# First expert stage: halves of two units added by GpSimd, and the users of one PSUM bank moved to the last of each four places

## The chip, the cores and the metric

The kernel runs on one core of a Trainium2 chip. The metric is device time in microseconds (us) for one execution of the whole program; less is better.

## What is computed

A decoder of two layers on x of 64 batches x 128 tokens x 128 channels. Each layer has a self-attention, a cross-attention and a feed-forward part with experts, each added to x. The change lies in the feed-forward part of the first layer alone (called f0 here):

```python
h = x @ Wm + bm                                   # x is layer-normed
t = h.reshape(bs * L_ * H, HD)                    # H = 8 heads of HD = 16 channels
w = jax.nn.softmax(t @ expert_emb, axis=-1)       # E = 16 experts
topw, topi = jax.lax.top_k(w, 2)
hmid = jax.nn.gelu(jnp.einsum('td,edi->tei', t, W1) + b1, approximate=False)
eo = jnp.einsum('tei,eio->teo', hmid, W2) + b2    # all 16 experts
sel = jnp.take_along_axis(eo, topi[:, :, None], axis=1)
out = (sel * topw[:, :, None]).sum(axis=1).reshape(bs, L_, d) @ Wo + bo
```

## The kernel before

Each engine has an instruction list written out by hand; semaphores order them against each other. The six parts of the decoder run one after the other. Stage f0 works in 16 steps of 4 batches (512 tokens, one free dimension of 512). Three steps are in flight: while step t is routed, the experts of M = t - 1 are computed, and the combination of O = t - 2 is finished.

A step has 32 places (`PAIRS`, the variable n in every engine's `step`). At each place TensorE runs one pair of first-layer products into two of the five `hid` banks (`first_layer`, tile f_hid), and ScalarE takes them through Gelu (f_act_out). Four places make a unit, so a step has 8 units: 4 rows of heads times 2 halves of the experts. The second layer of a unit (`second_layer`, tile f_exp, two PSUM banks g = 0 and 1) runs one unit later, at the second and third place of each four; VectorE weighs each of the two banks with the routing weights (`weigh`, f_prod <- f_exp, f_spread) at the third and fourth place. So unit 0 of M is weighed at places 6 and 7, unit 7 of M at places 2 and 3 of the next step. The product for bank g of unit u + 1 waits until bank g of unit u has been weighed.

The rest shares one PSUM bank, `misc`: transposes of the normed input, the projection h, the router's logits, the gathering of weighed products (`combine`, f_misc <- f_prod, f_gather), the output projection, and the transposes of the chosen weights. Each waits until VectorE has read what lay there before.

The routing of step t runs from the logits (`route_logits`) over some 20 VectorE operations to f_wT, the chosen weights transposed. SyncE stores f_wT to f_scratch in DRAM, waits for that, and issues 16 loads of 256 KB that spread it over the partitions (f_spread), 8 for each half of the units. The first half must have landed before unit 0 of that step is weighed, that is at place 6 of the next step; the second half is needed 16 places later.

## Time and profile before

| | us |
|---|---|
| three runs | 3198.48, 3213.16, 3176.91 (median 3198.48) |
| the profiled execution | 3188.25 |
| its span, first to last instruction | 3186.5 |
| from the first f_wT of stage f0 to its last | 834.4 to 1474.2 |

All rows are of the one profiled execution. PE is TensorE's matmuls, PEld its weight loads, DVE VectorE, ACT ScalarE, POOL GpSimd, SPq the queue that SyncE's transfers are issued from. In a timeline a row has start, duration, engine, line, operation, output <- inputs, shapes, how many were merged, and in brackets the engine's idle time before it with what ended it. One product of the kernel appears as two records where its inputs are plain f32 (f_exp x8 is one bank of one unit).

### The profile page before, as it was taken

The numbers are of one execution on the slowest core, as the hardware profiler recorded it, in microseconds if no ns is written. First come the engines' busy times: TensorE is split into PE (matmuls) and PEld (weight loads), VectorE is DVE, ScalarE is ACT, GpSimd is POOL, SyncE is SP. The second block draws the span as 40 slices with busy tenths as digits, with TensorE's granted clock in tenths as the row PEclk, the third lists the DMA queues.
The fourth block names the chain that finished last, engine by engine and source line by source line (L and its number), as shares of the span: only waits on it lengthen the run. The fifth ranks groups of instructions, "written<-read, shape, count | busy, mean of one in ns | idle before, by whom it ended". The sixth has DMA issues, their size and how long they took to land. (4 is left out here: it accounts for less than half of the span.)

```text
span 3186.5 us, 72961 instructions
## 1 busy us (share of the span) xinstructions
PE 2772.3 (87%) x21120; PEld 1643.3 (52%) x21120; DVE 2219.4 (70%) x5401; ACT 1738.0 (55%) x3579; POOL 1197.7 (38%) x2098
## 2 busy tenths in 40 slices
PE   4999799997599988889498888879999789999997
PEld 2555455554122222222255544535555478888886
DVE  4999777776776777775576666537777666666664
ACT  2444356665378888888265665546666433333332
POOL 4544466664101101010487777646666400000000
PEclk9999899999699999999698997779999889999998
DMA  4333356664466655565366777636666400000001
GB/s 97 79 73 76 69 97 100 98 97 70 79 133 129 124 116 117 117 122 123 34 83 67 75 76 67 66 48 101 97 96 100 94 1 1 0 0 0 0 0 53
DMA packets 254505, 237.21 MB, mean 74 GB/s; under 512 B 162381, under 2 KB 225359, under 8 KB 250035
## 3 DMA queue, kind: packets, MB, share of 16 engines
q1 hardware_dynamic: 200627, 176.03, 33.1%
q0 software_dynamic: 53760, 59.73, 12.2%
q8 instruction: 59, 0.97, 0.1%
q14 instruction: 59, 0.48, 0.1%
HBM read 84.65 MB, written 8.39 MB: 29 GB/s over the span
## 5 line engine op out<-in xcount | busy, mean ns | idle before, releaser
L1115 ACT ACTIVATE f_act_out<-f_hid 128x512 f32<-128x512 f32 x1024 | 530.2, 611 | 119.2 <-PE f_hid L1302 118.4
L689 DVE TENSOR_REDUCE c_negmax<-c_bank 128x4 f32<-128x480 f32 x512 | 334.9, 656 | 115.2 <-PE c_bank L856 108.5
L533 ACT ACTIVATE c_probs<-c_bank 120x512 f32<-120x512 f32 x512 | 297.2, 595 | 171.1 <-PE c_bank L868 170.6
L1508 ACT ACTIVATE f_silu<-f_bank 128x512 f32<-128x512 f32 x256 | 151.7, 598 | 350.7 <-PE f_bank L1635 350.5
L868 PE MATMUL a_bank<-stacks_q_blocks,stacks_k_stack 96*128 96x512 f32 (+1 forms) x512 | 280.1, 549 | 34.9 <-issue 14.4
L1170 DVE SCALAR_TENSOR_TENSOR f_prod<-f_exp,f_b,f_spread 128x512 f32<-128x512 f32 x256 | 187.1, 744 | 171.5 <-PE f_exp L1310 150.7
L1310 PE MATMUL f_exp<-f_act_out,f_w 128*32 128x512 f32 x2048 | 280.0, 619 | 8.3 <-DVE f_prod L1170 6.8
L294 POOL DMA_DIRECT2D stacks_q_blocks<-c_q_parts x512 | 278.7, 551 | 18.6 <-issue 14.6
L856 PE MATMUL c_bank<-stacks_k_blocks,stacks_q_hi 128*128 128x480 f32 x512 | 245.1, 480 | 45.0 <-DMA stacks_k_blocks<-c_k_parts 41.6
L1302 PE MATMUL f_hid<-f_h_stack,f_w 50*128 50x512 f32 x1024 | 236.0, 487 | 45.9 <-ACT f_act_out L1115 44.2
L1605 DVE TENSOR_TENSOR f_h<-f_bank,f_silu 128x512 f32<-128x512 f32 x256 | 174.1, 689 | 129.0 <-ACT f_silu L1508 72.8
L1302 PEld LDWEIGHTS f_hid<-f_h_stack,f_w 50*128 50x128 f32 x1024 | 92.1, 187 | 323.3 <-ACT f_act_out L1115 282.3
L1642 PEld LDWEIGHTS f_bank<-f_wd,f_h 128*128 128x128 f32 x2048 | 248.0, 191 | 9.9
L1642 PE MATMUL f_bank<-f_wd,f_h 128*128 128x128 f32 x2048 | 248.8, 275 | 0.0
L689 DVE TENSOR_REDUCE a_negmax<-a_bank 128x4 f32<-128x512 f32 x256 | 172.1, 680 | 104.5 <-PE a_bank L856 104.4
L868 PE MATMUL c_bank<-stacks_q_blocks,stacks_k_stack 97*120 97x512 f32 x512 | 227.5, 445 | 0.0
L880 PE MATMUL a_bank<-a_probs,a_v_ext 128*32 128x128 f32 x4096 | 223.3, 298 | 2.2 <-ACT a_probs L533 1.4
L301 POOL DMA_DIRECT2D stacks_q_blocks<-c_q_parts x256 | 138.4, 548 | 230.0 <-PE c_bank L868 220.8
L1467 POOL TENSOR_TENSOR x_sb<-x_sb,f_xn 128x512 f32 (+1 forms) x16 | 22.5, 1408 | 534.7 <-DVE f_xn L1533 523.7
L880 PE MATMUL c_bank<-c_probs,c_v_ext 120*32 120x128 f32 x4096 | 217.6, 285 | 0.6 <-ACT c_outT L471 0.5
L1633 PE MATMUL f_bank<-f_x_hi,f_w_hi 128*128 128x512 f32 x512 | 212.1, 414 | 0.0
L1634 PE MATMUL f_bank<-f_x_lo,f_w_hi 128*128 128x512 f32 x512 | 200.6, 392 | 0.0
(236 smaller groups left out, 5825.5 us busy)
## 6 DMA issues: line engine op xcount, KB each, us to landing
f_spread<-f_scratch SPq DMA_DIRECT2D x256, 256.0 KB, 8.3
stacks_q_blocks<-c_q_parts POOLq DMA_DIRECT2D x768, 32.0 KB, 3.8
stacks_k_stack<-c_k_parts SPq DMA_DIRECT2D x192, 120.0 KB
stacks_q_blocks<-a_q_parts SPq DMA_DIRECT2D x384, 32.0 KB
stacks_q_blocks<-a_q_parts POOLq DMA_DIRECT2D x384, 32.0 KB, 3.1
stacks_k_stack<-a_k_parts POOLq DMA_DIRECT2D x96, 128.0 KB, 4.0
f_h_stack<-f_h_parts SPq DMA_DIRECT2D x96, 128.0 KB, 13.8
stacks_q_hi<-c_q_parts SPq DMA_DIRECT2D x64, 128.0 KB
```

The costliest lines, as they stand in the source:

```text
L294: eng.dma_start(raw_words(q_blocks[s.ring][at:at + 8, j, :]), rows_of(q_parts, s.ring, 0, j)).then_inc(landed["stack"][eng.engine][s.ring] ...
L533: act.activation(probs[:keys, n, :], scoreT_ps[n % 2][:keys, :], ACT.Exp, scale=scale).then_inc(probs_ready, 1)
L689: dve.tensor_reduce(out=negmax[:, B.ring, :].rearrange("p (j q) -> p j q", j=4)[:, :, g * G + b], in_=score_ps[n % 2][:, 0:4 * keys].rearr ...
L856: pe.matmul(score_ps[n % 2][:, 0:4 * keys], head(q_hi[B.ring][:], g, b, SEQ), heads4(k_blocks[B.ring][:], g, b, keys), start=True, stop=Tr ...
L868: pe.matmul(scoreT_ps[n % 2][:keys, :], head(k_stack[C.ring][0:rows], g, b, keys), heads4(q_blocks[C.ring][0:rows], g, b, SEQ), start=True ...
L880: pe.matmul(out_ps[32 * j:32 * j + 32, g * SEQ:(g + 1) * SEQ], v_ext[:keys, s.ring, b, 4 * g + j, :], probs[:keys, n, j * SEQ:(j + 1) * SE ...
L1115: act.activation(act_out[:, k % 16, :], hid_ps[:, k % HID_BANKS, :], ACT.Gelu).then_inc(act_ready, 1)
L1302: pe.matmul(hid_ps[:, (2 * n + g) % HID_BANKS, :], w1[at:at + ROWS, 128 * c:128 * c + 128], h_stack[s.ring][at:at + ROWS, row, :], start=T ...
L1310: pe.matmul(exp_ps[32 * i:32 * i + 32, g, :], w2[:, 4 * half + i, :], act_out[:, (8 * u + 2 * i + g) % 16, :], start=True, stop=True, tile ...
L1633: pe.matmul(ps[:], w_hi[:, col:col + 128], x_h, start=True, stop=False)
L1634: pe.matmul(ps[:], w_hi[:, col:col + 128], x_l, start=False, stop=False)
L1642: last = pe.matmul(y_ps[e % 2][:, b * EMB:(b + 1) * EMB], h[:, 2 * (e % 2) + c, b * SEQ:(b + 1) * SEQ], wd[:, e, c, :], start=(c == 0), st ...
```

## The change

Within stage f0:

- GpSimd gets `add_halves`: for each pair of units (the two halves of the experts of one row of heads) and each g it adds the two weighed products in SBUF, eight additions of 128x512 in a step. `combine` then gathers only the sum, four products at two places of a step where there were four products at four places, and waits on the sums (`pair_sum`) instead of the weighed products. VectorE waits on `pair_sum` before it writes a place of f_prod again.
- All users of `misc` on TensorE stand at the last place of a four: 3, 7, 11, 15, 23, 27, 31 (before: 0, 4, 7, 13, 17, 20, 23, 26, 29). The projection h of a step moves from the end of the step before to place 3 of its own.
- The routing on VectorE and ScalarE moves with it, four places later: the logits are read at place 12 instead of 8, and f_wT is written at place 28 instead of 24. The weighing of the units stays where it was.

```diff
+                def add_halves(s, pair):
+                    even, odd = (2 * pair) % 4, (2 * pair + 1) % 4
+                    for g in range(2):
+                        pool.wait_ge(prod_ready, s.count(2 * UNITS, 4 * pair + 3 + g))
+                        pool.tensor_tensor(prod[:, odd, g, :], prod[:, even, g, :], prod[:, odd, g, :], ALU.add).then_inc(pair_sum, 1)
...
+                    M, O = t.back(1), t.back(2)
+                    if live(O):
+                        add_halves(O, 3)
+                    if live(t):
+                        pool.wait_ge(hhi_ready, t.count(1, 1))
...
+                    if live(M):
+                        add_halves(M, 0)
+                    if live(t):
+                        pool.wait_ge(tanh_ready, t.count(1, 1))
...
+                    if live(M):
+                        add_halves(M, 1)
+                    if live(t):
+                        pool.wait_ge(sum_ready, t.count(1, 1))
...
+                    if live(M):
+                        add_halves(M, 2)
...
-                        if n == 10 and live(t):
+                        if n == 14 and live(t):
                             act.wait_ge(shifted_ready, t.count(1, 1))
...
-                        need(dve, comb_mm, s.count(16, (8 if u >= 4 else 0) + (4 if u % 2 else 0) - 4))
+                        need(dve, pair_sum, s.count(8, 2 * (u // 2) - 2))
+                        if u % 2:
+                            need(dve, comb_mm, s.count(8, 4 if u >= 4 else 0))
...
+                        if n == 0 and live(t):
+                            take_lnT(t)
+                        if n == 4 and live(t):
+                            take_h(t)
...
-                        if n == 8 and live(t):
+                        if n == 12 and live(t):
                             choose_top(t)
                             key_first(t)
-                        if n == 12 and live(t):
+                        if n == 16 and live(t):
                             root_of(t)
                             mark_first(t)
...
-                def combine(s, part, half):
-                    pe.wait_ge(prod_ready, s.count(2 * UNITS, 8 * part + 2 * half + 6))
-                    for u in (4 * part + half, 4 * part + half + 2):
+                def combine(s, part):
+                    pe.wait_ge(pair_sum, s.count(8, 4 * part + 4))
+                    for pair in (2 * part, 2 * part + 1):
                         for g in range(2):
-                            j = unit_of(u)[0] + 4 * g
+                            j = unit_of(2 * pair)[0] + 4 * g
                             q = j // 2
-                            pe.matmul(misc[32 * q:32 * q + 32, :], gather[:, j % 2, :], prod[:, u % 4, g, :], start=(half == 0), stop=(half == 1),
+                            pe.matmul(misc[32 * q:32 * q + 32, :], gather[:, j % 2, :], prod[:, (2 * pair + 1) % 4, g, :], start=True, stop=True,
                                       tile_position=(0, 32 * q)).then_inc(comb_mm, 1)
...
-                        if n == 7 and live(t):
+                            combine(O, 1)
+                        if n == 11 and live(t):
                             route_logits(t, O)
```

TensorE about unit 0 of a step, before. `f_exp` is one bank of a unit's second layer, line 1319 the combination, line 1339 the logits; the f_exp rows are the second bank of unit 7, the two of unit 0 and the first of unit 1.

```order
L1310 MATMUL f_exp<-f_act_out,f_w 32x512 x4
L1302 MATMUL f_hid<-f_h_stack,f_w 128x512 x4
L1319 MATMUL f_misc<-f_prod,f_gather 32x512 x4
L1302 MATMUL f_hid<-f_h_stack,f_w 128x512 x2
L1310 MATMUL f_exp<-f_act_out,f_w 32x512 x4
L1302 MATMUL f_hid<-f_h_stack,f_w 128x512 x2
L1310 MATMUL f_exp<-f_act_out,f_w 32x512 x4
L1302 MATMUL f_hid<-f_h_stack,f_w 128x512 x2
L1339 MATMUL f_misc<-f_emb,f_hT 128x128 x4
L1302 MATMUL f_hid<-f_h_stack,f_w 128x512 x4
L1310 MATMUL f_exp<-f_act_out,f_w 32x512 x4
```

The same place in the changed kernel (line 1331 the combination, line 1351 the logits); the f_exp rows are the second bank of unit 0 and the two of unit 1.

```order
L1322 MATMUL f_exp<-f_act_out,f_w 32x512 x4
L1314 MATMUL f_hid<-f_h_stack,f_w 128x512 x2
L1331 MATMUL f_misc<-f_prod,f_gather 32x512 x4
L1314 MATMUL f_hid<-f_h_stack,f_w 128x512 x4
L1322 MATMUL f_exp<-f_act_out,f_w 32x512 x4
L1314 MATMUL f_hid<-f_h_stack,f_w 128x512 x2
L1322 MATMUL f_exp<-f_act_out,f_w 32x512 x4
L1314 MATMUL f_hid<-f_h_stack,f_w 128x512 x2
L1351 MATMUL f_misc<-f_emb,f_hT 128x128 x4
```

The logits stood between the second layers of units 0 and 1, and now stand behind both banks of unit 1.

VectorE from the marking of the chosen experts to f_wT (line 1278), before; line 1274 copies the first half of the combination, line 1170 weighs one bank.

```order
L1225 TENSOR_TENSOR f_second<-f_keyed,f_top 128x512
L1227 TENSOR_TENSOR f_chosen<-f_first,f_second 128x512
L1229 TENSOR_TENSOR f_chosen<-f_chosen,f_expd 128x512
L1274 COPY f_combA<-f_misc 128x512
L1170 SCALAR_TENSOR_TENSOR f_prod<-f_exp,f_b,f_spread 128x512 x2
L1138 TENSOR_SCALAR f_xn<-x_sb,f_mv,f_rstd 128x128 x4
L1278 COPY f_wT<-f_misc 128x512
```

The same place in the changed kernel (line 1292 writes f_wT, line 1284 copies the first half of the combination, line 1185 weighs).

```order
L1284 COPY f_combA<-f_misc 128x512
L1240 TENSOR_TENSOR f_second<-f_keyed,f_top 128x512
L1242 TENSOR_TENSOR f_chosen<-f_first,f_second 128x512
L1244 TENSOR_TENSOR f_chosen<-f_chosen,f_expd 128x512
L1151 TENSOR_SCALAR f_xn<-x_sb,f_mv,f_rstd 128x128 x4
L1185 SCALAR_TENSOR_TENSOR f_prod<-f_exp,f_b,f_spread 128x512 x2
L1292 COPY f_wT<-f_misc 128x512
```

The three operations that make f_chosen moved behind the copy of the combination, and two banks are weighed between the norm and f_wT.

VectorE from f_wT to the weighing of unit 0 of the step that it belongs to (the last row), before.

```order
L1278 COPY f_wT<-f_misc 128x512
L1170 SCALAR_TENSOR_TENSOR f_prod<-f_exp,f_b,f_spread 128x512 x2
L1175 COPY f_lnT<-f_misc 128x512
L1170 SCALAR_TENSOR_TENSOR f_prod<-f_exp,f_b,f_spread 128x512
L1180 TENSOR_SCALAR f_hT<-f_misc,f_bm 128x512
L1182 TENSOR_SCALAR f_h_parts<-f_misc,f_bm 128x512
L1170 SCALAR_TENSOR_TENSOR f_prod<-f_exp,f_b,f_spread 128x512 x3
L1252 TENSOR_TENSOR f_combT<-f_misc,f_combA 128x512
L1170 SCALAR_TENSOR_TENSOR f_prod<-f_exp,f_b,f_spread 128x512 x2
```

The same in the changed kernel.

```order
L1292 COPY f_wT<-f_misc 128x512
L1185 SCALAR_TENSOR_TENSOR f_prod<-f_exp,f_b,f_spread 128x512 x2
L1190 COPY f_lnT<-f_misc 128x512
L1185 SCALAR_TENSOR_TENSOR f_prod<-f_exp,f_b,f_spread 128x512 x2
L1195 TENSOR_SCALAR f_hT<-f_misc,f_bm 128x512
L1197 TENSOR_SCALAR f_h_parts<-f_misc,f_bm 128x512
L1185 SCALAR_TENSOR_TENSOR f_prod<-f_exp,f_b,f_spread 128x512 x2
```

Between f_wT and unit 0 six banks were weighed, and now it is four; the copy of f_combT moved behind unit 0.

## Rows read from the trace of the kernel before

**Rows 1.** The page: busy time and share of the span of each engine.

```profile
PE 2772.3 (87%) x21120; PEld 1643.3 (52%) x21120; DVE 2219.4 (70%) x5401; ACT 1738.0 (55%) x3579; POOL 1197.7 (38%) x2098
```

**Rows 2.** Stretches, two steps from logits to logits: length, busy times, granted clock, DMA.

```profile
1109.85:1152.00 42.15, 37.62 (x253) 11.88 (x251) 30.77 (x45) 34.52 (x67) 4.20 (x4) 1.00 0.63 124
1152.00:1195.19 43.19, 39.05 (x252) 12.03 (x250) 30.85 (x45) 34.48 (x67) 4.20 (x4) 0.96 0.63 121
```

**Rows 3.** Line 1278 (f_wT): shortest, median, longest ns; first and last start.

```profile
L1278 DVE COPY f_wT<-f_misc x16: 680/685/693, 834.4 to 1474.2; 128x512 f32<-128x512 f32 x16
```

**Rows 4.** Timeline of one step, from its logits to its f_wT.

```profile
1109.85 1.16 PE L1339 MATMUL f_misc<-f_emb,f_hT 128*128 128x128 f32 x8
...
1122.47 1.41 DVE L1170 SCALAR_TENSOR_TENSOR f_prod<-f_exp,f_b,f_spread 128x512 f32<-128x512 f32 x2 [0.20 <-DVE f_second L1201]
...
1123.28 1.07 PE L1310 MATMUL f_exp<-f_act_out,f_w 128*32 128x512 f32 x8 [0.59 <-DVE f_prod L1170]
...
1128.05 0.68 DVE L1225 TENSOR_TENSOR f_second<-f_keyed,f_top 128x512 f32<-128x512 f32 x1
...
1128.19 1.06 PE L1319 MATMUL f_misc<-f_prod,f_gather 128*32 128x512 f32 x8 [0.43 <-DVE f_prod L1170]
...
1129.18 0.50 PE L1302 MATMUL f_hid<-f_h_stack,f_w 50*128 50x512 f32 x2
...
1129.62 1.07 PE L1310 MATMUL f_exp<-f_act_out,f_w 128*32 128x512 f32 x8
1130.10 0.68 DVE L1274 COPY f_combA<-f_misc 128x512 f32<-128x512 f32 x1
...
1131.04 1.06 PE L1310 MATMUL f_exp<-f_act_out,f_w 128*32 128x512 f32 x8
...
1132.46 0.65 PE L1357 MATMUL f_misc<-const_ident,f_chosen 128*128 128x128 f32 x4
...
1132.92 1.11 DVE L1138 TENSOR_SCALAR f_xn<-x_sb,f_mv,f_rstd 128x128 f32 x4
...
1133.94 0.69 DVE L1278 COPY f_wT<-f_misc 128x512 f32<-128x512 f32 x1
```

**Rows 5.** Timeline, f_wT and the weighing of its unit 0, at three steps.

```profile
834.44 0.69 DVE L1278 COPY f_wT<-f_misc 128x512 f32<-128x512 f32 x1 [0.18 <-PE f_misc L1357]
...
850.60 1.41 DVE L1170 SCALAR_TENSOR_TENSOR f_prod<-f_exp,f_b,f_spread 128x512 f32<-128x512 f32 x2 [9.93 <-DMA f_spread<-f_scratch]
...
1006.42 0.68 DVE L1278 COPY f_wT<-f_misc 128x512 f32<-128x512 f32 x1
...
1023.78 1.41 DVE L1170 SCALAR_TENSOR_TENSOR f_prod<-f_exp,f_b,f_spread 128x512 f32<-128x512 f32 x2 [1.48 <-DMA f_spread<-f_scratch]
...
1091.78 0.69 DVE L1278 COPY f_wT<-f_misc 128x512 f32<-128x512 f32 x1
1092.50 0.53 SPq L1042 DMA_DIRECT2D f_scratch<-f_wT  x1
...
1095.31 10.01 SPq L1047 DMA_DIRECT2D f_spread<-f_scratch  x16
...
1108.40 0.75 DVE L1170 SCALAR_TENSOR_TENSOR f_prod<-f_exp,f_b,f_spread 128x512 f32<-128x512 f32 x1 [0.73 <-PE f_exp L1310]
```

**Rows 6.** Waits of VectorE between 870 and 1480 us: total, times, longest.

```profile
DVE f_prod L1170 <- DMA f_spread<-f_scratch: 3.3, 2, 1.9
```

**Rows 7.** Stretches of 2 us about the reciprocal, in two steps; columns as in group 2.

```profile
1164.00:1166.00 2.00, 1.07 (x10) 0.34 (x10) 1.80 (x4) 2.00 (x5) 0.00 (x0) 1.00 0.07 8
1166.00:1168.00 2.00, 2.00 (x16) 0.21 (x8) 1.93 (x5) 0.72 (x2) 0.00 (x0) 0.50 0.00 0
1168.00:1170.00 2.00, 2.00 (x14) 0.46 (x10) 1.59 (x3) 0.52 (x2) 0.86 (x1) 0.65 0.00 0
1122.00:1124.00 2.00, 1.23 (x10) 0.34 (x10) 1.80 (x4) 2.00 (x6) 0.00 (x0) 1.00 0.00 0
```

**Rows 8.** Groups of GpSimd in stage f0: count, busy us, mean ns, idle before.

```profile
L1068 POOL TENSOR_TENSOR x_sb<-x_sb,f_bo 128x512 f32 (+1 forms) x15 | 19.2, 1282 | 0.0
L1065 POOL TENSOR_TENSOR f_h_parts<-f_hT,f_h_parts 128x512 fp32r<-128x512 f32 x15 | 19.2, 1281 | 216.4 <-DVE f_h_parts L1182 216.4
```

More of the change, by code:

```diff
@@ new lines, in add_halves @@
+                def add_halves(s, pair):
[3 more added lines that the diff above has]
+                        pool.tensor_tensor(prod[:, odd, g, :], prod[:, even, g, :], prod[:, odd, g, :], ALU.add).then_inc(pair_sum, 1)
+                def step(t):
+                    M, O = t.back(1), t.back(2)
[3 more added lines that the diff above has]
+                        pool.wait_ge(hhi_ready, t.count(1, 1))
+                        pool.wait_ge(hT_ready, t.count(1, 1))
+                        need(pool, stacked[M.ring], M.half(96, 1) if not t.static or t.off > 0 else 0)
+                        pool.tensor_tensor(h_parts[:, 1, :], hT[:], h_parts[:, 0, :], ALU.subtract).then_inc(hlo_ready, 1)
+                        pool.wait_ge(xn_done, t.count(1, 1))
+                        pool.tensor_tensor(x_sb[:, t.ds(GF), :], x_sb[:, t.ds(GF), :],
+                                           bo[:].unsqueeze(1).broadcast_to([128, GF, EMB]), ALU.add).then_inc(x_biased, 1)
+                    if live(M):
+                        add_halves(M, 0)
+                    if live(t):
+                        pool.wait_ge(tanh_ready, t.count(1, 1))
+                        need(pool, inv_ready, t.count(1, 0))
+                        pool.sem_inc(den_free, 1)
+                        pool.tensor_scalar(den, expd[:], -1.0, 1.0, ALU.mult, ALU.add).then_inc(den_ready, 1)
+                    if live(M):
+                        add_halves(M, 1)
+                    if live(t):
+                        pool.wait_ge(sum_ready, t.count(1, 1))
+                        pool.wait_ge(expd_ready, t.count(1, 1))
+                        need(pool, chosen_ready, t.count(1, 0))
+                        pool.tensor_tensor(grp(expd[:]), grp(expd[:]), per_head(2), ALU.mult).then_inc(share_ready, 1)
+                    if live(M):
+                        add_halves(M, 2)
@@ L1103, in step @@
                             act.activation(expd[:], shifted[:], ACT.Tanh, scale=0.125).then_inc(tanh_ready, 1)
-                        if n == 14 and live(t):
+                        if n == 18 and live(t):
                             act.wait_ge(root_ready, t.count(1, 1))
                             act.activation(expd[:], expd[:], ACT.Square).then_inc(squared, 1)
-                        if n == 15 and live(t):
+                        if n == 19 and live(t):
                             act.wait_ge(squared, t.count(1, 1))
@@ L1235, in add_y @@
                     dve.tensor_tensor(xs, misc[:], xs, ALU.add).then_inc(y_added, 1)
-                take_lnT(Step(0, 0))
-                take_h(Step(0, 0))
                 def step(t):
@@ L1275, in step @@
                         if n == 24 and live(t):
+                            mark_chosen(t)
+                        if n == 25 and live(t.back(-1)):
+                            normalise(t.back(-1))
+                        if n == 28 and live(t):
                             dve.wait_ge(chosen_mm, t.count(1, 1))
@@ L1278, in step @@
                             dve.tensor_copy(wT[:], misc[:]).then_inc(wT_ready, 1)
-                        if n == 27 and live(t.back(-1)):
-                            take_lnT(t.back(-1))
                 ph.run_steps(dve, step)
@@ L1360, in _ @@
                 transpose_input(Step(0, 0))
-                project_h(Step(0, 0))
                 def step(t):
@@ L1373, in step @@
                                 second_layer(s, u, n % 4 - 1)
-                        if n == 0 and live(O):
+                        if n == 7 and live(O):
                             if live(t):
@@ L1393, in step @@
                                 pe.wait_ge(shifted_ready, t.count(1, 1))
-                            combine(M, 0, 0)
-                        if n == 20 and live(M):
-                            combine(M, 0, 1)
-                        if n == 23 and live(t):
+                            combine(M, 0)
+                        if n == 27 and live(t):
                             transpose_chosen(t, M)
-                        if n == 26 and live(N):
+                        if n == 31 and live(N):
                             transpose_input(N)
-                        if n == 29 and live(N):
-                            project_h(N)
+                        if n == 3 and live(t):
+                            project_h(t)
                 ph.run_steps(pe, step)
```

50 lines of the change are left out of this document (12 added, 38 removed).

## The prediction

> **What bounds the kernel now.** The page first: TensorE is busy 87% of the span, and no other engine is near it [rows 1]. But the change touches one stage, so the second view is the stage by step. From the first f_wT to the last there are fifteen steps in 1474.2 - 834.4 = 639.8 us [rows 3], 42.65 us a step, a fifth of the span. In a step of 42.15 us TensorE is busy 37.6, ScalarE 34.5, VectorE 30.8 and GpSimd 4.2 [rows 2]. No engine is full, so the step's length is a chain of handovers, and the third view is the timeline along that chain.
>
> It has two halves. From the logits to f_wT a step takes 1133.94 - 1109.85 = 24.09 us [rows 4], most of it VectorE in one row of operations; TensorE's second layer waits in it for VectorE (0.59 us at 1123.28). From f_wT to the weighing of unit 0, 1108.40 - 1091.78 = 16.62 us [rows 5], VectorE waits for TensorE. Beside that second half runs a transfer. The store of f_wT is issued at 1092.50, the 16 loads from 1095.31 on [rows 5]. When their first half lands is seen only where VectorE waited for it: 850.60 - 834.44 = 16.16 us after f_wT in one step, 1023.78 - 1006.42 = 17.36 in another [rows 5]. Between 870 and 1480 us VectorE waited for such a load twice, 3.3 us together [rows 6]. So the load lands about when it is wanted: the cover is 16.62 us long and the transfer 16.16, half a microsecond of slack that no share of busy time shows.
>
> **The part that the change is good for.** Two of four passes of the combination go from TensorE. One pass holds it for 1129.18 - 1128.19 = 0.99 us [rows 4], so 2.0 us a step. The eight additions on GpSimd cost 1.28 us each by its other two-input additions of the same size [rows 8], 10.3 us a step on an engine that is busy 4.2 of 42. They lie beside other work as long as a sum is ready when its combination is due. The nearest case is place 23: units 2 and 3 are weighed from 1122.47 on, with the addition to x between their banks (1.41 + 0.68 us), 14.7 us after the logits; plus 1.28 is 16.0. TensorE comes to that combination at 13.43 (the f_exp of 1123.28) plus 1132.46 - 1129.62 = 2.84 for two banks and two hid pairs [rows 4], 16.27. So they cost nothing by 0.3 us, and if that is gone, the copy of the combination still isn't due until 18.2 (below). At place 7 the sum has four places. GpSimd's old work stands behind additions whose inputs are older than its own: the 1 - tanh of place 14 behind unit 1 (place 11), the share of place 21 behind unit 3 (place 19), and the low part of h (place 4) behind unit 7 (place 3). Nothing there becomes later than the 1.28 us of one addition. The transfers of h, which SyncE issues after the 16 loads as before, get some 24 places to land instead of 32, and cost nothing.
>
> **The part that moves.** The routing stands four places later on all engines, but unit 0 is still weighed at place 6. Between f_wT and unit 0 there are now 10 places instead of 14. The cover of the load shrinks in proportion to 16.62 x 10/14 = 11.9 us, less one combination that stood in it, 10.9 us. The transfer is the same store and the same loads, 16.16 us. So a new wait of about 5.3 us stands in front of unit 0 in every step, and it is in VectorE's queue: behind it wait the rest of the weighing, f_combT and the next logits' reduction. TensorE runs on until its second layer of unit 1, which needs a bank that unit 0 frees, and the logits now stand behind both banks of unit 1. That closes a loop which was open before, where the logits went out ahead of unit 1, so that 1.48 us of waiting at 1023.78 cost nothing:
>
> - f_wT to unit 0: 16.16 us [rows 5]. With 17.36 in perhaps two steps of 15, as it was before, the mean is 16.3.
> - Unit 0 to the logits: 0.81 us until TensorE gets the bank (1123.28 - 1122.47), then two banks and two hid pairs, 2.84 [rows 4]: 3.65.
> - Logits to f_wT: VectorE's row of operations is the same up to the weighing behind the second reduction, 1122.47 - 1109.85 = 12.62. From there it takes weighing, addition to x, keys, shares and weighing again (1128.05 - 1122.47 = 5.58), the copy of the combination (0.68), the three operations to f_chosen (1130.10 - 1128.05 = 2.05), the norm (1.02) and, new at this place, two weighed banks (1.41) [rows 4]: 23.36. The copy is not held up, since its combination ends at 16.27 + 1.06 = 17.3 and VectorE is there at 18.2.
>
> Together 16.3 + 3.65 + 23.36 = 43.3 us, against 42.15 for a step of today in which nothing disturbs the clock, and 42.65 for the mean.
>
> **The clock.** Today's mean holds another half microsecond, and its source decides the rest. In one step of [rows 7] TensorE worked 1.07 us in the two before 1166, the clock was then granted at 0.50, the 1.2 GHz level, until about 1169, and the step was 1.04 us longer than the other of [rows 2]. In the step before, TensorE worked 1.23 us in the same stretch and the clock stayed up. So the same pauses drop it in one step and not in the next, and the 0.5 us of the mean is that in about half of the steps. The changed loop has a far longer pause. In the 5.3 + 0.81 us until unit 1 is released TensorE has only two hid pairs, one bank, a combination and two more pairs to do, some 3.7 us (0.44 for a pair, 1129.62 - 1129.18, and 0.99 for a bank or a combination), so it stands still for 2.4 us at a stretch, or 4 if the wait is of 7 us. I take one drop in each step, and behind unit 0, where TensorE is what the loop waits for: at 1.2 GHz for 3.2 us, as from 1165.9 to 1169.1, it loses 1.6 us. No drop at all is the lower bound, 0; a second one about the reciprocal, as today, adds 1.04.
>
> The Trainium skill, in "TensorE: Matmul & The Clock Gate", section "HAM oscillation — how this bites in real kernels", says that a loop which waits for a transfer in each round lets the array's clock fall in each round, and that the cost is paid every time. By it the sum is the one with a drop a step; by the rate in today's trace it would be the one with half of that. Nothing in today's steady steps pauses that long, so no row settles it.
>
> **The sum.** 43.3 + 1.6 = 44.9 us a step, 2.3 more than 42.65; in 15 steps 34. The last step, which routes nothing, loses two passes and gains one addition in its tail, -1. That is +33 us on the profiled execution, 3188 to 3221. The median of the runs lies 10 us above that execution, and a change of this kind goes on top of either: 3198.5 + 33 = 3231. The three runs of before lie 36 us apart, so about 1%, 32 us, is what a measurement of this kernel can tell from no change.
>
> **Rivals.**
>
> - *The loop, but the clock falls no more often than now*: 43.3 + 0.5 a step, +17, 3215. For it speaks that TensorE has work left when the wait begins; against it, that shorter pauses already drop the clock.
> - *Two drops a step, or a load that lands late*: 45.9 a step with the second drop, +49, 3247; with 17.36 for each load besides, 47.0, +64. For it speaks that the place about the reciprocal keeps its pauses, and has one pass less of the combination near it.
> - *The load lands in time after all* (the faster side). If the loads were not the limit, the step would be 10.9 to unit 0, then a hid pair, a bank, a pair, a combination and two pairs to unit 1 and 2.84 more to the logits (about 6.6), and 23.36: 40.8 us, -28, or 3170, and a little less if TensorE gains on the proportion. It decides if the transfer takes under about 12 us. Against it: the shortest that the trace shows is 16.16, and nothing in the change touches the transfer.
> - *VectorE and GpSimd in each other's way.* Each addition that starts just as VectorE needs the same memory path could hold it for up to 1.28 us. One addition a step lies beside the long row of operations (behind unit 3, where the keys are made): +19 on top of the forecast, 3250. No row of before has a GpSimd addition beside a VectorE operation with two SBUF inputs; beside the weighing, one input of which is in PSUM, VectorE takes its usual time.
>
> For this last one, the Trainium skill, "SBUF — State Buffer", section "Who interferes with whom", says that a VectorE operation with two SBUF inputs and a GpSimd operation that reads SBUF share one read interface, and that the second to start waits for the whole of the first. By it the addition behind unit 3 would be held or hold once a step; without it, the price is nothing.
>
> **How the numbers follow.** The forecast, a loop with one drop a step: 0.45, centred on the 1% bound, half of it beyond. The loop with few drops 0.24; with two drops or late loads 0.20; held by GpSimd 0.06; loads in time 0.05. Slower by over 1%: 0.23 + 0.20 + 0.06 = 0.49. Faster by over 1%: 0.04. Within: 0.47. The range leaves out the faster rival and the far end of the late loads: from no drop at all (43.3, +9, less some 8 us by which runs may differ) to two drops and a late load here and there (+60), 3200 to 3259.
>
> **What would show it.** VectorE's wait of f_prod for f_spread should appear in all 15 steps, 5 to 7 us each, where it was 3.3 us in all. From one f_wT to the next should be 43 to 46 us; f_wT to unit 0 16.2, unit 0 to the logits 3.7 to 5.5, logits to f_wT about 23.4. Stretches with the clock at 0.50 should stand behind unit 0 in most steps. f_misc <- f_prod should have half its products, GpSimd eight more additions of about 1.3 us a step, and nothing should wait long for them. I am wrong if f_wT to unit 0 is clearly under 16 us, or if the logits go out without waiting for unit 0.

## The result and the profile after

The changed kernel took 3249.99 us (median of 4 runs, 3228.09 to 3261.84) against 3191.08 for the kernel before (4 runs, 3176.91 to 3213.16): a ratio of 1.017, with a 95% interval of 1.009 to 1.025. It is slower, by 59 us where 33 were forecast, and inside the range; the interval leaves open whether by more or less than 2%. The profiled execution has a span of 3248.5 us against 3186.5, 62 us more. Executions differ mostly in what lies behind the loop of f0, hardly touched by any edit below: it took from 1680 to 1738 us in the profiled ones, the longer the more of it TensorE spent at half its clock, so kernels are compared by the step of the loop as well as by medians.

The page after. TensorE has 256 records less (128 products) and GpSimd 128 additions more, and no share of busy time tells of the loss [rows 1]:

```profile
PE 2784.6 (86%) x20864; PEld 1642.1 (51%) x20864; DVE 2220.6 (68%) x5401; ACT 1737.7 (53%) x3579; POOL 1367.8 (42%) x2226
```

The line of f_wT, now 1292 (shortest, median, longest ns; first and last start):

```profile
L1292 DVE COPY f_wT<-f_misc x16: 676/678/692, 833.4 to 1535.4; 128x512 f32<-128x512 f32 x16
```

Fifteen steps took 1535.4 - 833.4 = 702.0 us, 46.80 a step, where they took 639.8, 42.65 a step [rows 3]. The difference, 62.2 us, is all of the 62: what lies behind the loop neither gained nor lost. Two steps from logits to logits, to hold beside [rows 2]: TensorE, VectorE and ScalarE about as busy, GpSimd with 14.8 us in place of 4.2, longer stretches, a granted clock of 0.92 and 0.90.

```profile
1093.07:1138.16 45.09, 38.12 (x236) 11.85 (x234) 30.67 (x45) 34.53 (x67) 14.78 (x12) 0.92 0.60 116
1138.16:1184.11 45.95, 39.19 (x237) 11.96 (x235) 31.10 (x45) 34.54 (x67) 14.79 (x12) 0.90 0.57 112
```

The timeline of one step, from f_wT over unit 0 and the logits (line 1351) to the next f_wT, for [rows 4, 5]:

```profile
1117.06 0.68 DVE L1292 COPY f_wT<-f_misc 128x512 f32<-128x512 f32 x1
...
1117.77 0.53 SPq L1042 DMA_DIRECT2D f_scratch<-f_wT  x1
...
1120.57 10.00 SPq L1047 DMA_DIRECT2D f_spread<-f_scratch  x16
...
1133.06 1.41 DVE L1185 SCALAR_TENSOR_TENSOR f_prod<-f_exp,f_b,f_spread 128x512 f32<-128x512 f32 x2 [6.39 <-DMA f_spread<-f_scratch]
1133.86 1.93 PE L1322 MATMUL f_exp<-f_act_out,f_w 128*32 128x512 f32 x8 [3.57 <-DVE f_prod L1185]
...
1138.16 1.16 PE L1351 MATMUL f_misc<-f_emb,f_hT 128*128 128x128 f32 x8
...
1149.01 0.51 PE L1314 MATMUL f_hid<-f_h_stack,f_w 50*128 50x512 f32 x2 [1.58 <-ACT f_act_out L1128]
...
1150.50 0.61 PE L1314 MATMUL f_hid<-f_h_stack,f_w 50*128 50x512 f32 x2 [0.99 <-ACT f_act_out L1128]
...
1151.61 1.94 PE L1322 MATMUL f_exp<-f_act_out,f_w 128*32 128x512 f32 x8 [0.50 <-DVE f_prod L1185]
1151.64 2.96 POOL L1062 TENSOR_TENSOR f_prod<-f_prod 128x512 f32<-128x512 f32 x2 [8.35 <-DVE f_prod L1185]
...
1152.73 0.74 DVE L1232 TENSOR_TENSOR f_keyed<-f_second,f_rank 128x512 f32<-128x512 f32 x1
...
1158.36 0.69 DVE L1284 COPY f_combA<-f_misc 128x512 f32<-128x512 f32 x1 [1.34 <-PE f_misc L1331]
...
1163.37 0.68 DVE L1292 COPY f_wT<-f_misc 128x512 f32<-128x512 f32 x1
```

The reader should see three things. VectorE stands for 6.39 us in front of unit 0, 16.00 us after f_wT, and TensorE 3.57 us in front of unit 1. The bank of unit 1 then takes 1.93 us where a bank took 1.06 or 1.07 [rows 4]: half the clock. And behind waits for ScalarE (1.58 and 0.99 us) the bank at 1151.61, about the reciprocal, takes 1.94 again, so that VectorE waits 1.34 us for the combination that it copies at 1158.36, a wait that the step of [rows 4] did not have.

The wait for the load, between 870 and 1540 us, for [rows 6] (3.3 us in all before):

```profile
DVE f_prod L1185 <- DMA f_spread<-f_scratch: 79.6, 12, 8.1
```

Two more waits at the same place, 6.2 and 7.5 us, have no releaser in the trace, so VectorE stands there in each of the fourteen whole steps of that stretch.

Stretches of 2 us behind unit 0 and about the reciprocal of that step, for [rows 7] (the columns as there):

```profile
1130.00:1132.00 2.00, 0.29 (x4) 0.00 (x0) 0.00 (x0) 1.88 (x4) 0.00 (x0) 1.00 1.20 254
...
1134.00:1136.00 2.00, 2.00 (x10) 0.34 (x7) 1.12 (x3) 0.00 (x0) 0.00 (x0) 0.50 1.17 238
...
1148.00:1150.00 2.00, 0.51 (x2) 0.19 (x2) 1.90 (x4) 2.00 (x5) 0.00 (x0) 1.00 0.00 0
...
1152.00:1154.00 2.00, 2.00 (x10) 0.28 (x2) 1.97 (x4) 0.88 (x2) 2.00 (x2) 0.50 0.00 0
```

TensorE was busy 0.29 us in one stretch and 0.51 in another, and behind each the clock was granted at half. Reading all such stretches of the fourteen steps behind the first and adding up the part at half (a clock of 0.75 over 2 us counts as 1 us) gives 164 us at 1.2 GHz in 28 places, two in each step; before it was 31 us in 8 places. The same sum is meant by "us at half the clock" below.

GpSimd's groups in the stage, for [rows 8]:

```profile
L1062 POOL TENSOR_TENSOR f_prod<-f_prod 128x512 f32<-128x512 f32 x118 | 156.2, 1334 | 407.2 <-DVE f_prod L1185 406.5
...
L1075 POOL TENSOR_TENSOR x_sb<-x_sb,f_bo 128x512 f32 (+1 forms) x15 | 19.2, 1280 | 0.0
```

An addition took 1.33 us in the mean where 1.28 was taken, and no engine waited for one.

### The profile page after: what moved, and what is told of

Read it like the earlier page. It is cut to its first block and busy times, and to the rows that moved or that the text cites. A ratio compares the mean times of both kernels' runs of the same rounds, so it can differ in the third digit from the quotient of the medians.

```text
span 3248.5 us, 72651 instructions
## 1 busy us (share of the span) xinstructions
PE 2784.6 (86%) x20864; PEld 1642.1 (51%) x20864; DVE 2220.6 (68%) x5401; ACT 1737.7 (53%) x3579; POOL 1367.8 (42%) x2226
## 5 line engine op out<-in xcount | busy, mean ns | idle before, releaser
L1322 PE MATMUL f_exp<-f_act_out,f_w 128*32 128x512 f32 x2048 | 321.9, 706 | 68.2 <-DVE f_prod L1185 66.1
L1062 POOL TENSOR_TENSOR f_prod<-f_prod 128x512 f32<-128x512 f32 x128 | 168.9, 1329 | 442.9 <-DVE f_prod L1185 441.8
L1314 PE MATMUL f_hid<-f_h_stack,f_w 50*128 50x512 f32 x1024 | 249.9, 516 | 43.0 <-ACT f_act_out L1128 42.9
```

Source lines behind the costliest of these rows:

```text
L1314: pe.matmul(hid_ps[:, (2 * n + g) % HID_BANKS, :], w1[at:at + ROWS, 128 * c:128 * c + 128], h_stack[s.ring][at:at + ROWS, row, :], start=T ...
L1322: pe.matmul(exp_ps[32 * i:32 * i + 32, g, :], w2[:, 4 * half + i, :], act_out[:, (8 * u + 2 * i + g) % 16, :], start=True, stop=True, tile ...
```

## The experiments

The theory after the result: the load of the weights is now on the path in every step, and the clock falls twice a step, at a price of some 1.7 us each time. The rivals: the additions (late sums, or VectorE and GpSimd in each other's way), and a cost of the places alone that has nothing to do with the load. "Step" below is the mean over the fifteen from the first f_wT to the last of the profiled execution.

**1. Quarter loads.** The changed kernel; SyncE issues 32 loads of half the size, by pair of units, and each pair waits for its own eight.

```diff
-                        for half in range(2):
+                        for jj in range(4):
...
-                                sp.dma_start(spread[r][at:at + 31:2, 8 * half:8 * half + 8, :],
+                                sp.dma_start(spread[r][at:at + 31:2, 4 * jj:4 * jj + 4, :],
...
-                        if u % 4 == 0:
-                            dve.wait_ge(spread_in[s.ring][u // 4], s.half(128, 1))
+                        if u % 2 == 0:
+                            dve.wait_ge(spread_in[s.ring][jj], s.half(128, 1))
```

> The changed kernel with one thing different: the 16 loads of the routing weights are cut into 32 of half the size, ordered by pair of units, and each pair waits for its own 8 loads. Unit 0 then waits for a quarter of the weights instead of half. Theory (the loop from f_wT over the load, unit 0 and the logits back to f_wT sets the step): f_wT to unit 0 falls from 16.2 us to about 11.3 (store and its wait 3.5, eight loads issued in 5.0, the last landing 2.5 to 3 later), the pause before unit 1 shrinks to under 1 us and the low clock behind unit 0 goes with it, so the step goes from 46.8 to 40 to 42 us: 3150 to 3180 us, 70 to 100 less than the changed kernel. Rival (the additions on GpSimd, or the places themselves, make the step long): the step stays at 45 us or more, 3225 or more.

Measured: 3141.68 us, ratio 0.986 (0.981 to 0.990). One step of its timeline:

```profile
1119.39 0.68 DVE L1292 COPY f_wT<-f_misc 128x512 f32<-128x512 f32 x1
...
1122.91 20.15 SPq L1047 DMA_DIRECT2D f_spread<-f_scratch  x32
...
1130.29 0.75 DVE L1185 SCALAR_TENSOR_TENSOR f_prod<-f_exp,f_b,f_spread 128x512 f32<-128x512 f32 x1 [0.79 <-DMA f_spread<-f_scratch]
...
1136.00 1.16 PE L1351 MATMUL f_misc<-f_emb,f_hT 128*128 128x128 f32 x8
```

Here 32 issues take 20.15 us where 16 took 10.00, the same for each, and unit 0 has its weights 10.90 us after f_wT in place of 16.00, since its eight carry half as much; the wait is 0.79 us. The step is (1445.5 - 832.2)/15 = 40.89. Behind unit 0 the clock stays at 1.00 in all of the fourteen whole steps; about the reciprocal it still falls in each. The wait for the load, with the drop behind it, was worth 46.80 - 40.89 = 5.9 us a step, more than the whole loss of 4.1, and with a short one the change is a gain.

**2. The additions alone.** The kernel before with GpSimd's additions, the combination in one pass at places 5 and 21 (before, two passes at 0 and 4, and at 17 and 20), and nothing else moved.

```diff
-                        if n == 0 and live(O):
+                        if n == 5 and live(O):
...
-                            combine(O, 1, 0)
-                        if n == 4 and live(O):
-                            combine(O, 1, 1)
+                            combine(O, 1)
...
-                        if n == 17 and live(M):
+                        if n == 21 and live(M):
```

> The kernel before with the GpSimd additions and the two single passes of the combination (at places 5 and 21), all else at its old places: the logits ahead of unit 1, f_wT at place 24. Theory: no loop over the load is closed, the waits for the load stay at 1 us or less, and the two passes saved give 0 to 1.5 us a step: 3165 to 3195 us. Rival (additions and their waits cost): 1 to 4 us a step more, 3205 to 3250, with TensorE or VectorE waiting for f_prod sums.

Measured: 3208.26 us, ratio 1.008 (1.004 to 1.012): the theory missed, and the rival's range held. The step is (1499.1 - 836.6)/15 = 44.17, and the logits to f_wT take 26.6 us against 24.09 [rows 4]. Two things stand there. The clock falls about the reciprocal in each of the 14 whole steps (143 us at half the clock in all); one of them, in stretches of 2 us:

```profile
1128.00:1130.00 2.00, 1.17 (x8) 0.37 (x4) 1.93 (x4) 1.80 (x4) 0.00 (x0) 1.00 1.09 132
1130.00:1132.00 2.00, 0.77 (x6) 0.27 (x10) 1.76 (x4) 2.00 (x5) 0.00 (x0) 0.74 0.45 54
1132.00:1134.00 2.00, 2.00 (x10) 0.34 (x10) 1.97 (x4) 1.24 (x3) 0.00 (x0) 0.50 0.00 0
```

And two operations of VectorE beside GpSimd's additions were slow, 1.20 and 1.65 us in the mean (lines 1239 and 1241) for 0.68 and 0.69. Experiments 6, 9 and 10 go on from there.

**3. The places alone.** The changed kernel with four passes of TensorE in place of the additions, two at place 7 and two at place 23.

```diff
-                    pe.wait_ge(pair_sum, s.count(8, 4 * part + 4))
-                    for pair in (2 * part, 2 * part + 1):
+                    for half in range(2):
+                        pe.wait_ge(prod_ready, s.count(2 * UNITS, 8 * part + 2 * half + 6))
+                        for u in (4 * part + half, 4 * part + half + 2):
```

> The changed kernel without the additions: its places, but the combination in four passes (two at place 7, two at place 23) straight from the weighed products. Theory: the same loop over the load, the extra pass at place 7 lies in the pause, that at place 23 costs up to 0.5 us: 46.5 to 47.5 us a step, 3245 to 3260 us. Rival (the additions made the loss): near the kernel before, 3180 to 3200.

Measured: 3269.80 us, ratio 1.028 (1.020 to 1.035); the step is (1555.5 - 835.8)/15 = 47.98, and VectorE waited for the load 14 times, 91.8 us. Time and step are a little above what was expected. The places make the loss by themselves; at these places the additions win back 47.98 - 46.80 = 1.2 us a step.

**4. TensorE kept busy behind unit 0.** The changed kernel, the first-layer products of place 9 issued ten times in place of once.

```diff
+                    again = {9: 9}.get(n, 0)
+                    for k in range(again + 1):
...
+                            if k == again:
+                                mm.then_inc(hid_mm, 1)
```

> The changed kernel, with TensorE repeating the first-layer products of place 9 nine times more (same result) in the pause ahead of unit 1's second layer. The load still lands 16.2 us after f_wT. Theory (the pause lowers the clock, and the low clock behind unit 0 costs 1.5 us a step): unit 0 to the logits falls from 5.3 to about 3.7 us, stretches at 0.50 behind unit 0 go, the step from 46.8 to about 45.2: 3225 us. Rival (the low clock is hidden behind other waits, or isn't due to this pause): no change, 3250; if the repeats are too long for the pause, slower than that.

Measured: 3216.84 us, ratio 1.011 (1.002 to 1.020), the step (1506.4 - 831.4)/15 = 45.00. Unit 0 to the logits takes 3.65 to 3.75 us in twelve of the fifteen steps, and 5.23 in the three where the clock fell all the same. That is the forecast's 3.65, and its price for this drop, 1.58 for 1.6. More work on the waiting engine made the step 1.8 us shorter.

**5. Quarter loads on the kernel before.** The edit of the first experiment.

> The kernel before with the loads of the weights cut into quarters: 32 loads of half the size, ordered by pair of units, each pair of units waiting for its own eight, as in the run with quarter loads on the changed kernel. Theory (the load costs time only where its first user follows it without other work between, which the moved places made of it): in the kernel before VectorE waited for the load 2 times in 15 steps, 3.3 us together, so cutting the load gives 0 to 4 us: 3180 to 3195, a step of 42.4 to 42.7 us. Rival (quarter loads are better wherever they stand, since the transfers collide less with the stack's): the step falls here too, by 1 us or more, 3165 to 3172. A second rival (16 more issues on SyncE and smaller pieces cost): 3195 to 3215, seen as the stack's loads starting later.

Measured: 3185.28 us, ratio 1.000 (0.997 to 1.002). The step is (1472.7 - 832.7)/15 = 42.67:

```profile
L1278 DVE COPY f_wT<-f_misc x16: 679/684/692, 832.7 to 1472.7; 128x512 f32<-128x512 f32 x16
```

The same loads are worth (46.80 - 40.89) x 15 = 89 us in the loop of the changed kernel (108 by the medians, the rest of it behind the loop) and nothing here. They are no better as such; the places made them late.

**6. The additions alone, kept busy.** Experiment 2, and first-layer products repeated in the pause behind the reciprocal.

```diff
+                    again = {15: 4, 16: 2, 17: 2}.get(n, 0)
```

> The kernel before with the GpSimd additions alone, as in the run of the additions, and with first-layer products repeated at places 15, 16 and 17 (four, two and two times more), work of no use that fills TensorE's pause behind the reciprocal. Theory (the additions alone lost because the pause behind the reciprocal was followed by half the clock in all of the 14 whole steps of that run, 10.2 us in each, at the price of the logits to f_wT in 26.6 against 24.1 us): the clock stays at 1.00 there, the step falls from 44.4 to 41.7 to 42.5, and the run is at 3160 to 3185, not slower than the kernel before. Rival (the sums come late: GpSimd's additions hold the combination or VectorE's next unit, and the low clock is beside it): the step stays at 44 or more, 3205 to 3235, though the clock is 1.00 there. In between, if the repeats only shorten the drop to some steps: 3185 to 3205.

Measured: 3224.99 us, ratio 1.012 (1.008 to 1.015), the step (1509.1 - 830.7)/15 = 45.23. The theory fell and the rival's range held: with half as much time at the low clock (75 us), the step is no shorter. One step whose clock was 1.00 there:

```profile
1134.74 2.94 POOL L1062 TENSOR_TENSOR f_prod<-f_prod 128x512 f32<-128x512 f32 x2
1134.81 1.75 DVE L1239 TENSOR_TENSOR f_second<-f_keyed,f_top 128x512 f32<-128x512 f32 x1
1136.59 1.63 DVE L1241 TENSOR_TENSOR f_chosen<-f_first,f_second 128x512 f32<-128x512 f32 x1
...
1137.73 1.06 PE L1337 MATMUL f_misc<-f_prod,f_gather 128*32 128x512 f32 x8 [2.38 <-POOL f_prod L1062]
```

A TensorE at full clock comes early to the combination and waits for GpSimd's sum, 2.38 us. And two operations of VectorE take 1.75 and 1.63 us that take 0.68 and 0.69 alone.

**7. Quarter loads, kept busy.** Experiment 1, with repeats about the reciprocal.

```diff
+                    again = {19: 4, 20: 2, 21: 2}.get(n, 0)
```

> The changed kernel with quarter loads, and with first-layer products repeated at places 19, 20 and 21 (four, two and two times more) in the pause behind the reciprocal. Theory (what is left of the low clock in the run with quarter loads, 95 us in 14 steps, 3.4 to 10.2 a step, costs 0 to 2 us a step: the logits to f_wT take 24.1 to 25.9 there, and 22.8 in the one step that had least of it): the step falls from 40.9 to 39.4 to 40.3 and the run is 10 to 22 us below the run with quarter loads: 3118 to 3132. Rival (VectorE's own chain from the logits to f_wT sets the step there, and the clock costs next to nothing): the same as with quarter loads or, with the repeats in the way, slower, 3140 to 3160.

Measured: 3140.01 us, ratio 0.986 (0.982 to 0.990), on 4 runs. The step is (1424.3 - 832.2)/15 = 39.47, 1.4 below experiment 1 as the theory had it, with the logits to f_wT at mostly 23.40 in the steps without a drop:

```profile
L1292 DVE COPY f_wT<-f_misc x16: 671/679/693, 832.2 to 1424.3; 128x512 f32<-128x512 f32 x16
```

The median, 3118 to 3132 by the theory, does not show it: in the profiled executions what lies behind the loop took 1698.6 us here and 1680.1 in experiment 1. Experiments 11 and 12 take that up.

**8. Both pauses filled.** The changed kernel with its own loads, and repeats in both places.

```diff
+                    again = {9: 9, 19: 4, 20: 2, 21: 2}.get(n, 0)
```

> The changed kernel, its loads as they are, with first-layer products repeated in both of TensorE's pauses: at place 9 nine times more, at places 19, 20 and 21 four, two and two times more. Theory (the forecast missed because the clock fell twice in a step, once behind unit 0 and once about the reciprocal, and each costs 1.5 to 1.9 us): with neither, the step is the sum of the trace of before without a drop, 16.2 + 3.65 + 23.4 = 43.2, and the run lies (43.2 - 42.65) x 15 = 8 us over the kernel before: 3185 to 3210; logits to f_wT 23.2 to 24.0, unit 0 to the logits 3.65. Rival (the second drop is a consequence, the time from the logits to f_wT is set by VectorE, which waits for the sums or shares a port with GpSimd): the step stays at the 45.0 of the run with only the first pause filled, 3210 to 3230.

Measured: 3208.65 us, ratio 1.005 (1.002 to 1.009). In the profiled execution (3232.29 us) the mean step is 44.56, and the repeats kept the clock up at both places in three steps alone, which took 42.94, 42.80 and 42.73 us. The last of them:

```profile
1374.45 0.68 DVE L1292 COPY f_wT<-f_misc 128x512 f32<-128x512 f32 x1
...
1390.17 1.41 DVE L1185 SCALAR_TENSOR_TENSOR f_prod<-f_exp,f_b,f_spread 128x512 f32<-128x512 f32 x2 [6.11 <-DMA f_spread<-f_scratch]
...
1393.82 1.16 PE L1355 MATMUL f_misc<-f_emb,f_hT 128*128 128x128 f32 x8
...
1417.18 0.68 DVE L1292 COPY f_wT<-f_misc 128x512 f32<-128x512 f32 x1
```

It is 15.72 from f_wT to unit 0, 3.65 to the logits and 23.36 to f_wT. The forecast's loop without the clock, 16.3 + 3.65 + 23.36, is on the chip in these steps, with the additions in it, and the second drop is a cost of its own. As a remedy the repeats worked in part only.

**9. The second pair cut short.** Experiment 6, with the additions of units 2 and 3 cut to 8 columns.

```diff
+                        cols = slice(0, 8) if pair == 1 else slice(0, TOK)
-                        pool.tensor_tensor(prod[:, odd, g, :], prod[:, even, g, :], prod[:, odd, g, :], ALU.add).then_inc(pair_sum, 1)
+                        pool.tensor_tensor(prod[:, odd, g, cols], prod[:, even, g, cols], prod[:, odd, g, cols], ALU.add).then_inc(pair_sum, 1)
```

> The run of the additions alone kept busy, with GpSimd's additions of the second pair of units cut from 512 columns to 8: the rest of that sum is left out of the result, all waits and all passes stay. In that run the clock was 1.00 about the reciprocal in most steps and the step was still 45.2 us (before 42.65): behind the reciprocal GpSimd added the second pair (2.94 us for both halves), VectorE's two operations beside it took 1.75 and 1.63 us where they take 0.68 and 0.69 in the kernel before, and TensorE waited 2.38 us for the sum. Theory (this pair is what the additions cost): both operations are back at 0.69, TensorE no longer waits for GpSimd, the step is 41.7 to 42.7 and the run at 3160 to 3190. Rival (the one combination at place 21 in the place of two at 17 and 20 holds TensorE's order, whoever makes the sum): the step stays over 44, 3205 or more.

Measured: 3158.92 us, ratio 0.989 (0.982 to 0.995); the step is (1448.8 - 832.2)/15 = 41.11, both a little under the theory's ranges, and no low clock was left in the whole steps. The same place of a step:

```profile
1115.22 0.81 POOL L1063 TENSOR_TENSOR f_prod<-f_prod 128x8 f32<-128x8 f32 x2
1115.29 0.68 DVE L1240 TENSOR_TENSOR f_second<-f_keyed,f_top 128x512 f32<-128x512 f32 x1
1116.00 0.69 DVE L1242 TENSOR_TENSOR f_chosen<-f_first,f_second 128x512 f32<-128x512 f32 x1
1116.08 1.07 PE L1338 MATMUL f_misc<-f_prod,f_gather 128*32 128x512 f32 x8 [0.25 <-POOL f_prod L1063]
```

One pair of additions, with the low clock that goes with it, was worth 45.23 - 41.11 = 4.1 us a step.

**10. The second pair elsewhere.** Experiment 9, and behind the short additions two of full size on tiles that nobody waits for (they are the line 1067 of the rows).

```diff
+                    if pair == 1:
+                        idle, words = raw_words(w1_hi[:]), raw_words(w1[:])
+                        for g in range(2):
+                            pool.tensor_tensor(idle[:, TOK * g:TOK * g + TOK], words[:, 0:TOK], words[:, TOK:2 * TOK], ALU.add)
```

> The run before it, and behind the shortened additions of the second pair GpSimd makes two additions of full size on tiles that nobody reads or writes in the loop (of no use, and nobody waits for them). So VectorE again has GpSimd's traffic beside it, but TensorE has no late sum to wait for. Theory A (both count: VectorE's two slowed operations stand on the way to f_wT): they take 1.2 to 1.8 us again, and the step lies between, 42.9 to 44.7, the run 3180 to 3215. Theory B (only the late sum costs; VectorE has time there): the operations are slow again and the step is that of the run before it within 0.3 us. Theory C (VectorE is slowed only by GpSimd writing f_prod, which the same step uses): the operations stay at 0.69 us, and the step is as in the run before it.

Measured: 3189.96 us, ratio 1.001 (0.997 to 1.005); the step is (1471.9 - 835.6)/15 = 42.42.

```profile
1125.78 2.96 POOL L1067 TENSOR_TENSOR f_w_hi<-f_w 128x512 f32<-128x512 f32 x2
1125.79 1.81 DVE L1246 TENSOR_TENSOR f_chosen<-f_first,f_second 128x512 f32<-128x512 f32 x1
1125.87 1.06 PE L1342 MATMUL f_misc<-f_prod,f_gather 128*32 128x512 f32 x8 [0.25 <-POOL f_prod L1063]
1127.64 1.66 DVE L1248 TENSOR_TENSOR f_chosen<-f_chosen,f_expd 128x512 f32<-128x512 f32 x1
```

Theory A held, a little under its range: two operations are slow again (1.81 and 1.66) though the tiles are other ones, the logits to f_wT take 25.34 us in place of 23.38, and the step is 42.42 - 41.11 = 1.3 longer (f_wT to the logits became 0.7 shorter). The rest, 45.23 - 42.42 = 2.8 us, goes with the late sum and the low clock behind it, which these runs do not tell apart: experiment 6 had 75 us at half the clock in its fourteen whole steps, and this one about 3.

**11 and 12. Quarter loads without and with the repeats, side by side.** The kernels of experiments 1 and 7.

> The run with quarter loads once more, beside the next one, to compare the two on one chip. Theory: as before, a step of 40 to 42 us, 3130 to 3150.

> The run with quarter loads and repeats at places 19 to 21 once more. In its first run the step was 39.4 to 40.1 us, 1.3 below that with quarter loads alone, but the median only 2 us lower. Theory A (the step counts, the first medians were of too few runs): 12 to 22 us below the run beside it. Theory B (the stages behind give it back: their low clock was 195 us there against 143 us): the same within 6 us, the loop again shorter by 15 to 22 us in the profiled execution and what follows it longer by as much.

Measured: 3154.11 us, ratio 0.987 (0.984 to 0.991), without, a little above what was expected, and 3129.94 us, ratio 0.981 (0.977 to 0.986), with the repeats; steps of (1446.8 - 834.1)/15 = 40.85 and (1428.4 - 835.8)/15 = 39.51 us. That is theory A, 24 us, a little more than its 12 to 22, and the intervals overlap. The medians of experiments 1 and 7 were 2 us apart with the same two steps, so 20 us between such kernels is shown by the steps and only made likely by the runs. Theory B is not borne out: what lies behind the loop was longer with the repeats in the first pair of profiled executions (1698.6 against 1680.1 us) and shorter in the second (1704.4 against 1737.5). The kernel with the repeats is the fastest version here, 60 us under the kernel before.

## Why the prediction held, and what was mis-sized

The time lies in the range, but the branch that happened is not the one that the forecast was built on. It is the rival with two drops a step, which had a chance of 0.20 and 3247 us. That this lies within 3 us of the median is in part luck: its step of 45.9 us was 0.9 too short, and it started from a median of 3198.5 that the fourth run moved to 3191.08.

**The loop held.** The load became the limit in each step, as forecast: f_wT to unit 0 took 16.24 us in the mean of the fifteen steps (16.3 forecast). Cutting the loads takes the loss away in the changed kernel and moves nothing in the one before, and the moved places make the loss without the additions (experiment 3); that shows the cover, not the transfer, to be what the change took. The rival that the load lands in time fell.

**Behind unit 0 held.** Unit 0 to the logits took 5.46 us in the mean, for 3.65 + 1.6 = 5.25.

**The clock term was too small.** The forecast took one drop a step, behind unit 0. The trace has two, and this is the step that missed: the logits to f_wT took 25.10 us in the mean of fifteen steps where 23.36 was summed. In the steps of experiments 7 and 8 in which the clock stayed up it took mostly 23.36 to 23.42, and in experiment 9, where the same operations stand in the old order, 23.38; so the sum of operations was right and the 1.74 us are the second drop, about the reciprocal. It had been seen in [rows 7], priced at 1.04 and given to the rival. It is longer as well: 82 us at half the clock in fourteen steps, 5.9 for each drop, against 31/8 = 3.9 before. So the clock costs 1.81 + 1.74 = 3.55 us a step in place of 1.6, and 46.80 - 44.9 = 1.9 is the whole miss; over fifteen steps 28 us. Why the pause about the reciprocal now always ends in a drop, where before it was about one step in two, was not settled. In experiment 2, where the routing stands at its old places, it did too, and in experiment 3, with all four passes, as well; in all three kernels no pass of the combination follows at once behind that pause, as the one at place 17 did before. That this is the reason is a guess, as no run puts that pass back alone.

The Trainium skill, "TensorE: Matmul & The Clock Gate", section "HAM oscillation — how this bites in real kernels", tells of a loop whose wait for a transfer lets the clock fall in every round. The drop behind unit 0 agrees with it: it came in all of the fourteen whole steps. The other one is no wait for a transfer: there TensorE waits for ScalarE and VectorE (1.58, 0.99 and 0.50 us in the step shown).

**GpSimd's additions cost nothing on the path here, and by luck of place.** Nothing waited for a sum, as forecast, and the rival of the shared path took 0.05 us a step. It is f_keyed, an operation with two SBUF inputs that makes the keys (line 1217 before, 1232 now), which lies beside the additions of units 2 and 3 (shortest, median, longest ns; its line in the kernel before, then in the changed one, then the additions):

```profile
L1217 DVE TENSOR_TENSOR f_keyed<-f_second,f_rank x14: 680/681/682, 908.8 to 1465.5; 128x512 f32<-128x512 f32 x14
...
L1232 DVE TENSOR_TENSOR f_keyed<-f_second,f_rank x14: 733/735/751, 918.5 to 1526.4; 128x512 f32<-128x512 f32 x14
...
L1062 POOL TENSOR_TENSOR f_prod<-f_prod x115: 1268/1280/1727, 868.9 to 1536.1; 128x512 f32<-128x512 f32 x115
```

But the mechanism is real and large. In experiments 2, 6 and 10 two VectorE operations with two SBUF inputs lie beside two additions, and they take up to 1.8 - 0.7 = 1.1 us more each. The rows tell what decides. The first such operation ends 1.82 or 1.83 us after the start of the addition that it meets, whenever it starts itself: 1134.74 to 1136.56 in experiment 6, 1125.78 to 1127.60 in experiment 10, where it starts with the addition, and 1151.64 to 1153.47 in the changed kernel, where f_keyed starts 1.09 us behind it. So f_keyed comes when the first addition is nearly done and hardly waits; the second addition is the one that waits (1.73 us is the longest of line 1062), and nobody waits for it. The rival had the meeting right, once a step, and its price for the path wrong. The weighing, which reads PSUM, and the two reductions beside the additions keep their times, and with the routing four places later the three operations to f_chosen do not meet them. With the routing at the old places they do, and that kernel was slower by itself (experiments 2 and 6).

For this, the Trainium skill, "SBUF — State Buffer", section "Who interferes with whom", says that a VectorE instruction with two SBUF inputs and a GpSimd instruction that reads SBUF share one read interface. The rows agree: 1.81 and 1.66 us for 0.69 beside additions on tiles that VectorE does not touch, and two additions in 2.96 us where two take 2.53 elsewhere in the loop.

**The gain was there.** Two passes less are worth 1.2 us a step at these places (experiment 3 against the changed kernel); the forecast had 2.0 us of TensorE's time and took 1.0 of it off the cover of the load.

## What to carry to other kernels

Before moving the consumer of a transfer nearer to its start, look how late the transfer lands against that consumer, not how busy the queue is: half a microsecond of slack was the whole margin here, and pieces in the order of use got it back. When an engine's clock falls in a pause, price every place that has one: the forecast counted the new pause and gave the old one, which [rows 7] showed, to a rival. An addition given to GpSimd left VectorE's weighing from PSUM and its reductions alone here, but it and an operation with two SBUF inputs held each other up; so look what stands beside it in the order of the instructions, and which of the two the rest waits for.

## What the runs showed of the hardware

- The load of f_spread in 32 pieces in place of 16 costs 0.63 us (20.15/32) for each issue as before, and its first part was there 5 us sooner (10.90 against 16.00 us after f_wT, experiment 1).
- VectorE's operations of two SBUF inputs, 0.69 us alone, took 1.63 to 1.81 beside GpSimd's additions in experiments 6 and 10, while the two additions took 2.94 to 2.96 us for 2.53. The first of them ended 1.82 or 1.83 us after the addition's start, whether it started with it or 1.09 us behind it.
- Repeated products of no use, up to 18 at a place, kept TensorE's clock at 2.4 GHz in most steps (behind unit 0 in twelve of fifteen in experiment 4) and made the step shorter by 1.4 to 1.8 us (experiments 4 and 7); in experiment 6 they brought nothing, where TensorE waited 2.38 us for GpSimd's sum.
